# Loading k of the scans into the pair's own first quad in a four-layer mixture-of-experts kernel

## The diff under test

k of layers 1 to 3 goes into `nd[:, 0]` instead of `kv[:, 0]` (in layer 0 too, where every pair has quads of its own). Two loads are issued as the loop of a layer begins, for pairs 0 and 1; the loads of pairs 2 and 3 are issued once PE has transposed pairs 0 and 1, two steps of the loop after the last phase of those. The exponentials now wait for the add of the pair before, as they still write into the shared `kv`. The products trade places: the one for `kv[:, 0]` comes first, and the one for `nd[:, 0]` is made in place.

```diff
@@ block.sync
             def load_k(q):
-                sp.dma_start(kv[q.l][q.p][:, 0, :, :], fsideT[q.chunk * P:(q.chunk + 1) * P, q.batch:q.batch + 2, :]).then_inc(s_k[q.p], 16)
+                sp.dma_start(nd[q.l][q.p][:, 0, :, :], fsideT[q.chunk * P:(q.chunk + 1) * P, q.batch:q.batch + 2, :]).then_inc(s_k[q.p], 16)
...
                 load_k(Pair(l + 1, 0))
-                added = [pair_steps(l)[p, 5] for p in range(PAIRS_PER_LAYER - 1)]
+                load_k(Pair(l + 1, 1))
+                transposed = [pair_steps(l)[p, PHASES - 1] + 2 for p in range(PAIRS_PER_LAYER - 2)]
                 for r in range(ly.nb):
                     load_late(l, r)
-                    if r in added:
-                        q = Pair(l + 1, added.index(r) + 1)
-                        sp.wait_ge(s_add, q.n)
+                    if r in transposed:
+                        q = Pair(l + 1, transposed.index(r) + 2)
+                        sp.wait_ge(s_gtr, q.n - 1)
                         load_k(q)
@@ block.scalar
             def exps(q):
 
                 sc.wait_ge(s_k[q.p], 16 * (q.l + 1))
-                if q.l and q.n >= 2:
-                    sc.wait_ge(s_g, q.n - 1)
-                sc.activation(nd[q.l][q.p][:, 1, :, :], kv[q.l][q.p][:, 0, :, :], ACT.Exp)
-                sc.activation(kv[q.l][q.p][:, 1, :, :], kv[q.l][q.p][:, 0, :, :], ACT.Exp, bias=uu_flat[:, q.group:q.group + 1]).then_inc(s_ex, 1)
+                if q.l and q.p:
+                    sc.wait_ge(s_add, q.n)
+                sc.activation(nd[q.l][q.p][:, 1, :, :], nd[q.l][q.p][:, 0, :, :], ACT.Exp)
+                sc.activation(kv[q.l][q.p][:, 1, :, :], nd[q.l][q.p][:, 0, :, :], ACT.Exp, bias=uu_flat[:, q.group:q.group + 1]).then_inc(s_ex, 1)
@@ block.vector
                     ve.wait_ge(s_ex, q.n + 1)
-                    if q.l and q.n >= 2:
-                        ve.wait_ge(s_gtr, q.n - 1)
                     ve.tensor_scalar(n_d[:, 1, :, :], n_d[:, 1, :, :], EXP30, None, ALU.min)
                     link(ve.tensor_scalar(k_v[:, 1, :, :], k_v[:, 1, :, :], EXP30, None, ALU.min))
-                    tt(n_d[:, 0, :, :], n_d[:, 1, :, :], k_v[:, 0, :, :], ALU.mult)
-                    products[q.n] = tick(tt(k_v[:, 0, :, :], k_v[:, 1, :, :], k_v[:, 0, :, :], ALU.mult))
+                    tt(k_v[:, 0, :, :], k_v[:, 1, :, :], n_d[:, 0, :, :], ALU.mult)
+                    products[q.n] = tick(tt(n_d[:, 0, :, :], n_d[:, 1, :, :], n_d[:, 0, :, :], ALU.mult))
```

## What the kernel has to compute

```python
ek = jnp.exp(jnp.minimum(k, 30.0)); ekv = ek * v            # k = v = fside, (4, 256, 256)
# forward and backward over time: a = a * decay + ekv; b = b * decay + ek
euk = jnp.exp(jnp.minimum(u + k, 30.0))
num = nf + nb - ekv + euk * v
den = df + db - ek + euk
out = sigmoid(r) * (num / jnp.maximum(den, 1e-8)) * (0.8 + 0.2 * tf)     # r = x
x = x + ffn(out)                                            # routed experts, for each of 4 layers
```

## Where the time went without the edit

| what | value |
|---|---|
| median of 3 runs | 821.43 us (817.14 to 826.77) |
| the profiled execution | 818.14 us, span 816.4 us |
| PE busy | 593.6 us (73%) |
| DVE busy | 413.7 us (51%) |
| ACT busy | 320.1 us (39%) |
| POOL busy | 358.0 us (44%) |
| chain that ended last, PE | 33% of the span |
| chain that ended last, DMA | 8% |
| of it, loads of k (route<-in_fsideT) | 2% |

### One profiled run, no edit

One profiled execution on the slowest core, in us unless ns is written; L12 is line 12 of the kernel. 1 busy time (PEld: TensorE's weight loads), 2 busy tenths in 40 slices (PEclk: granted clock), 3 DMA queues, 4 the chain that ended last, 5 costly groups with the idle time before them and its releaser, 6 DMA issues.

```text
span 816.4 us, 10317 instructions
## 1 busy us (share of the span) xinstructions
PE 593.6 (73%) x2440; PEld 371.1 (45%) x2452; DVE 413.7 (51%) x851; ACT 320.1 (39%) x758; POOL 358.0 (44%) x282
## 2 busy tenths in 40 slices
PE   0033169999999551787764968889739999999991
PEld 0032135566666351344444535555434656565660
DVE  6997846767677125566643726557126112121221
ACT  4322044655544240565542446665423222222210
POOL 3201047787777403276660325887702302444332
PEclk9999999999999855899995899989958999999996
DMA  7980334665655561587746155766595201232317
GB/s 242 435 247 0 107 107 104 123 126 105 124 105 114 88 202 42 102 221 193 194 54 207 46 157 123 177 152 173 77 340 189 73 26 28 40 53 40 46 21 179
DMA packets 68373, 105.78 MB, mean 130 GB/s; under 512 B 12496, under 2 KB 57136, under 8 KB 67680
## 3 DMA queue, kind: packets, MB, share of 16 engines
q1 hardware_dynamic: 44512, 71.78, 26.5%
q0 software_dynamic: 23808, 33.35, 24.3%
HBM read 73.42 MB, written 31.68 MB: 129 GB/s over the span
## 4 chain that ended last, share of the span: by engine, by line
PE 33%; DMA 8%; DVE 6%; issue 6%; POOL 5%; ACT 4%; SPq 1%; ACTq 0%; POOLq 0%; DVEq 0%
PE ps L669 13%; PE ps L692 6%; PE ps L567 5%; PE ps L584 3%; POOL acc_dram L492 3%; DMA acc_dram<-yb,idx_map 2%; DMA route<-acc_dram 2%; POOL xg L483 2%; DMA xg<-xin_dram,idx_map 2%; DMA route<-in_fsideT 2%; PE ps L650 2%; DVE route L925 2%; PE ps L680 1%; SPq L369 1%; ACT L858 1%
## 5 line engine op out<-in xcount | busy, mean ns | idle before, releaser
L492 POOL DMA_INDIRECT acc_dram<-yb,idx_map x124 | 203.5, 1641 | 214.1 <-ACT yb L886 184.6
L669 PE MATMUL ps<-arena,tT 128*128 x588 | 265.9, 582 | 0.8 <-issue 0.2
L483 POOL DMA_INDIRECT xg<-xin_dram,idx_map x124 | 129.6, 1045 | 74.4 <-DVE idx_map L1142 37.9
L692 PE MATMUL ps<-arena,aT 128*128 (+1 forms) x588 | 155.0, 388 | 0.0
L669 PEld LDWEIGHTS ps<-arena,tT 128*128 128x128 f32 x588 | 108.0, 196 | 79.4 <-issue 70.0
L692 PEld LDWEIGHTS ps<-arena,aT 128*128 128x128 f32 (+1 forms) x588 | 100.2, 191 | 19.7 <-issue 11.4
L925 DVE TENSOR_TENSOR act<-s,ps 128x176 f32<-128x176 f32 (+2 forms) x85 | 39.9, 469 | 127.1 <-ACT s L858 93.0
L858 ACT ACTIVATE s<-ps 128x256 f32<-128x256 f32 (+2 forms) x124 | 50.2, 405 | 134.7 <-PE ps L669 134.6
L886 ACT ACTIVATE yb<-ps,xg 128x256 f32<-128x256 f32 x124 | 58.8, 474 | 92.5 <-PE ps L692 86.9
L650 PE MATMUL ps<-ident,xg 128*128 128x128 f32 x248 | 51.3, 290 | 47.7 <-ACT tT L848 25.9
L650 PEld LDWEIGHTS ps<-ident,xg 128*128 128x128 f32 x248 | 30.9, 145 | 75.9 <-issue 56.6
(11 more groups left out here) (164 smaller groups left out, 693.4 us busy)
## 6 DMA issues: line engine op xcount, KB each, us to landing
arena<-in_w SPq DMA_DIRECT2D x18, 768.0 KB, 5.3
arena<-in_w SPq DMA_DIRECT2D x4, 3072.0 KB, 20.1
arena<-in_w SPq DMA_DIRECT2D x17, 480.0 KB, 5.5
arena<-in_w SPq DMA_DIRECT2D x1, 6144.0 KB, 20.3
xin_dram<-route SPq DMA_DIRECT2D x4, 1024.0 KB, 4.6
acc_dram<-x_sb SPq DMA_DIRECT2D x4, 1024.0 KB, 7.4
x_sb<-acc_dram SPq DMA_DIRECT2D x16, 256.0 KB, 4.6
route<-acc_dram SPq DMA_DIRECT2D x16, 256.0 KB, 5.3
```

Source lines behind the costliest of these rows:

```text
L483: pool.indirect_dma_start(out=xg[:, q, 0:ly.row], out_offset=None, in_=xin_dram[l], in_offset=bass.IndirectOffsetOnAxis(ap=idx_map[:, r:r ...
L492: pool.indirect_dma_start(out=acc_dram[l][q], out_offset=bass.IndirectOffsetOnAxis(ap=idx_map[:, r:r + 1].bitcast(U32), axis=0), in_=yb[:, ...
L669: mm = pe.matmul(to[:, 0:w], tT[:, g % 2, c, :], W[l][:, bass.ds(e, 1), w1_at(c) + o:w1_at(c) + o + w].rearrange("p o n -> p (o n)"), star ...
L692: mm = pe.matmul(y_ps[g % 2][:, 0:D], aT[0:w, g % 2, j, :], W[l][0:w, bass.ds(e, 1), w2_at(j):w2_at(j) + D].rearrange("p o n -> p (o n)"), ...
```

## Expected

The prediction took the block loops to be bound by ACT waiting for k, loaded only after DVE's add; 5.6 us plus 0.5 us saved, less 0.9 us for extra loads, gave 816 us from 821.4, range 809 to 823 us.

## On the chip

The edit saved 0.76% of the run time.

The changed kernel takes 815.47 us (median of 20 runs, 810.18 to 819.52), the kernel before 821.38 us (20 runs, 814.37 to 830.18). The ratio is 0.9924, with a 95% interval from 0.9901 to 0.9947: about 6 us less, a small gain that is clear of the noise. The medians in this document are over all executions, while each ratio is worked out from those within 1.5% of the fastest of their kernel, so it can differ a little from the ratio of two medians.

A forecast was written before the change was run, and what follows sets the result against it.

The forecast's parts named there:

- The sum of the forecast: Whole kernel: 5.6 + 0.5 - 0.9 = 5.2 us less, from 821.4 to 816 us.
- Nearly all of the 5.6 us of layer 1's loop comes back: Layer 1's loop: ACT's idle time before three exponentials, 0.54, 2.75 and 2.30 us, is nearly all saved.
- The ground of the forecast: Block loops: DVE and PE have nothing else to do while ACT stands still, so its idle time comes back.
- ACT's table load of 1.28 us: Before the exponentials: ACT hides this under k's load, so less than the load's full 3 to 3.7 us is saved.
- 0.3 us per layer for the extra load: Beside each layer's first gathers: one more load of 256 KB costs 0.3 us for each of three layers.
- a way to no gain at all: Loop starts: two loads delay first gathers over 1 us in three layers, POOL's queue becomes the limit; about 822 us.
- Half of the 1.1 us of the other loops comes back: Outside layer 1's loop: about half of ACT's remaining 1.1 us of idle time is saved, counted as 0.5 us.
- Layer 0's loop gains nothing: Layer 0's loop: it shows next to no ACT wait for k, so nothing is gained.

## Looking back

### Why the prediction was right in its time and off in its terms

**The main cause.** The changed kernel is 5.9 us faster because ACT, which issues in order, no longer stands at a pair's exponentials until k has landed. With k put in its new place but loaded as late as before, the kernel took 823.22 us against 821.61 us for the kernel before (ratio 1.0007, interval 0.997 to 1.0044): without the early load nothing is gained. With the late loads of layer 1's loop made twice in a row, ACT's idle time grew by 11.4 us and the kernel by 10.6 us (interval 7.3 to 14.7): what is added to ACT's wait there is paid in full. The Trainium skill ("DMA: Bandwidth & Descriptors", Anatomy of one DMA, the two cost components) puts about 2.0 us of a DMA that GpSimd issues down to a fixed part that no size changes. By that, an estimate for 256 KB is 2.6 us. The twelve loads of k in the loops of the kernel before, which SP issues, took 3.0 us at the median.

**The predicted time** was 816 us, with 809 to 823; 815.47 us was measured. The chance of 0.71 lay on a change within 1%, and the ratio is 0.9924. The sum of the forecast, 5.2 us less, was right by terms that missed in both directions, so that it came within 1 us of the 5.9 us is in part luck.

**"Nearly all of the 5.6 us of layer 1's loop comes back": missed, about half came.** Four executions in which this loop had the late loads took 113.4, 113.5, 113.8 and 114.9 us (the kernel before, the late load in the new place, the load made twice in layer 2, and the change in the other loops alone). Three with the early loads took 110.7, 111.7 and 111.7 us. The means are 113.9 and 111.3 us: 2.6 us less. The 5.6 us were also those of one execution: in the four with late loads the waits for k came to 5.6, 3.9, 4.8 and 6.6 us, 5.2 us in the mean. The ground of the forecast, that the other engines stand idle while ACT waits, holds (PE stood idle for 3.30 us); what failed is the step from there to the end, that nothing else would take the place of the wait. The profiles show where the rest went:

- The forecast took ACT's table load of 1.28 us to stay hidden. It had been hidden under the load of k. Now it stands behind the wait for the add: 0.39 us of idle time and then the table load, so the exponential starts 1.37 us after the add's end. That is 0.8 us in this loop. With the two waits named in the other order the table load went ahead and the 1.37 us became 1.00 us. The Trainium skill ("ScalarE: Activation LUTs", What ACT_TABLE_LOAD costs) gives about 1283 ns for the table load itself; the trace agrees, with 1.28 us. It adds about 1380 ns for a drain at each switch. The trace doesn't bear that out here: the table load begins within 0.03 us of the end of ACT's instruction before it, where ACT waits for nothing, and the exponential follows it by 0.01 to 0.02 us.
- From pair 2's exponentials to pair 3's, 2.30 - 0.39 = 1.9 us of idle time went away, but that stretch is only 0.6 us shorter (21.6 us before, 21.0 us after); the stretch before it, from pair 1's to pair 2's, gained all of its idle time (22.0 and 19.8 us, with 2.4 us of idle time gone). A step at half of PE's clock and DVE's divisions had overlapped before. PE before the change (the first row is the first work after ACT's wait):

```profile
372.01 0.66 PE L650 MATMUL ps<-ident,xg 128*128 128x128 f32 x2 [3.30 <-ACT tT L848]
372.47 3.29 PE L669 MATMUL ps<-arena,tT 128*128 x4
375.60 0.38 PE L680 MATMUL ps<-ident,act 128*128 128x128 f32 x2
375.82 1.03 PE L692 MATMUL ps<-arena,aT 128*128 x4
376.68 0.63 PE L528 MATMUL ps<-ident,route 128*128 128x128 f32 x4
```

and after:

```profile
367.39 1.98 PE L670 MATMUL ps<-arena,tT 128*128 x4
...
371.79 0.66 PE L529 MATMUL ps<-ident,route 128*128 128x128 f32 x4 [1.29 <-DVE route L968]
373.24 0.62 PE L651 MATMUL ps<-ident,xg 128*128 128x128 f32 x2 [0.80 <-issue]
373.65 3.42 PE L670 MATMUL ps<-arena,tT 128*128 x4
```

  Four matmuls of the up product take 1.9 to 2.0 us at the high clock and 3.3 to 3.4 us in the slow steps. The windows of these stretches give the granted clock in the third column from the end (of the full 2.4 GHz; 0.50 is 1.2 GHz), before:

```profile
372.00:374.00 2.00, 1.99 (x4) 1.14 (x5) 0.40 (x2) 1.99 (x4) 0.00 (x0) 0.50 1.07 359
```

  and after:

```profile
373.20:375.00 1.80, 1.76 (x4) 1.08 (x5) 1.76 (x4) 0.00 (x0) 1.50 (x2) 0.53 0.80 168
```

  Before, the slow step followed PE's idle time of 3.30 us, DVE divided meanwhile, and the pair's transposes (L528) found their data ready. After, PE comes back sooner and at the high clock, but then waits 1.29 us for DVE's last phase and meets the slow step one block later. There everybody waits for it: ACT 0.71 us for PE, and DVE 2.15 us for ACT:

```profile
377.11 0.38 ACT L859 ACTIVATE s<-ps 128x256 f32<-128x256 f32 x1 [0.71 <-PE ps L670]
```

```profile
377.52 0.42 DVE L926 TENSOR_TENSOR act<-s,ps 128x256 f32<-128x256 f32 x1 [2.15 <-ACT s L859]
```

  The two other executions read at this place with the early loads show the same wait (1.31 us both) and the same slow step (3.67 and 3.50 us) behind it; four others with the late loads show the slow step (3.05 to 3.62 us) right behind the wait for k and no wait for DVE. That this costs the missing 1.3 us is read from the traces; no run changed the clock alone.
- The first stretch of the loop, to pair 0's exponentials, was 0.5 us longer with the early loads (means of 11.2 and 10.6 us over three and five executions). The forecast had 0.3 us per layer for the extra load beside the first gathers. In layer 0's loop the size fits too, as is said below; in layer 2's the first stretch was not longer. That the load is the cause is only argued. The forecast also named a way to no gain at all, early loads that cost the first gathers over 1 us in each of three layers; such a cost is in none of these loops.

**"Half of the 1.1 us of the other loops comes back": undersized.** With the change in the loops of layers 0 and 2 alone the kernel took 819.59 us, ratio 0.9968 (0.9937 to 1.0). The profile read for the forecast had 1.1 us of waits for k in layer 2's loop; three further executions with late loads there had 1.1, 1.3 and 2.7 us, so the mean is 1.6 us. Four such loops took 135.5 us in the mean (133.3 to 136.6), three changed ones 134.0 us (132.6 to 134.9): 1.5 us less, though the scatter is twice that. The stretch from pair 0's to pair 1's exponentials, where ACT had waited 0.8 to 1.0 us for k, is steadier: 20.6 to 21.7 us in the four with late loads and 20.0 to 20.2 us in the three changed ones. The profile of the kernel before happened to be the shortest of its group, which is why the two profiles alone seemed to show a loss of 1.1 us. In two of the three changed loops ACT still waited for k, 0.65 and 0.28 us for pair 0's, the first one loaded; in no loop with late loads did it. With the late loads of this loop made twice, the waits grew by 10.6 us and the kernel by 7.2 us (interval 3.5 to 10.4), so a good part of a wait passes here too. The forecast had counted half of the wait and gave no reason for the half.

**"Layer 0's loop gains nothing": right.** It took 186.1 us before and 186.5 us after, and ACT never waits for k there. Over all profiles it took 186.0 to 186.2 us with late loads (five) and 186.2 to 186.5 us with early ones (three): 0.3 us more in the mean, which is the price that the forecast set for the extra load.

**The sum.** The loops of layers 1 and 2 give 2.6 + 1.5 = 4.1 us, less 0.3 us in layer 0's, so 3.8 us of the 5.9 us; the interval of the ratio begins at 4.4 us. The 2 us that are left are not found in a place; single profiles scatter by more than that. The routing stage ahead of layer 1's loop was 3.6 us shorter in the profile after (28.4 against 32.0 us), but two executions in which the loop ahead of it, layer 0's, had late loads had 28.2 and 28.5 us there too, and one in which it had early loads had 31.4 us. The three routing stages together took 96.2 us before and 95.7 us after. So that is no effect of the change.

### What to carry to other kernels

An engine that issues in order and serves two jobs pays for the wait of one in the time of the other: look at the idle time directly ahead of the instruction, and ask for a place to put its data that is free earlier. Count less than all of such an idle time (here half) where a second dependence (here DVE's add, and behind it DVE's last phase) ends shortly before it: that one becomes the next wait, and what had been hidden (a table load, a slow step of PE) comes to light. Before splitting a gain of 1% by stages, take the lengths of the stages from several profiles; here one pair of profiles had a loop longer by 1.1 us that was 1.5 us shorter in the mean.

### What the runs showed of the hardware

- Which of two waits ahead of an activation is named first decides whether the table load overlaps the later one, since the wait named last lands ahead of the table load in the compiled program. With k named first and the add second, the table load waited for the add (idle 0.39 us before it); with the order turned, it started at once, and the exponential 0.37 us nearer to the add's end.
- A single load of 256 KB, issued by SP, took 3.0 us at the median of twelve in the kernel before and 3.4 us in the changed kernel. Two in a row, the second issued once the first had landed, lengthened ACT's waits in layer 1's loop by 3.6, 3.5 and 4.3 us.
- After PE had stood idle for 3.30 us in one piece its next block ran at a granted clock of 0.50. After 0.93 us of idle time the next block still ran at the high clock (1.98 us for the four matmuls), and only the one behind two further pieces of 1.29 and 0.80 us was slow. In this stretch taking idle time away moved the slow step and did not remove it.
